# Causal attention beside a GRU recurrence: four key widths (64, 128, 192, 256) instead of two (128, 256)

**Profiler page.** One profiled execution on the slowest core, in us unless ns is written; L12 is line 12 of the kernel. 1 busy time (PEld: TensorE's weight loads), 2 busy tenths in 40 slices (PEclk: granted clock), 3 DMA queues, 4 the chain that ended last, 5 costly groups with the idle time before them and its releaser, 6 DMA issues.

```text
span 851.6 us, 38036 instructions
## 1 busy us (share of the span) xinstructions
PE 747.9 (88%) x12926; PEld 648.3 (76%) x12926; DVE 685.5 (80%) x3700; ACT 463.7 (54%) x1792; POOL 278.2 (33%) x692
## 2 busy tenths in 40 slices
PE   4366999999999999999999999999999999637986
PEld 2134899988999999888888888888899988425344
DVE  3845788888888888888888888888888886847795
ACT  2445366666666666666666666666555555315411
POOL 2330333343343334433333333333333332013430
PEclk9777599999999999999999999999999999765899
DMA  7100000000000000000000000000000000000000
GB/s 251 28 1 2 3 15 12 12 12 12 25 12 12 12 12 12 12 23 5 16 12 12 12 12 12 12 12 0 3 0 0 0 0 2 0 0 1 1 20 31
DMA packets 13185, 13.54 MB, mean 16 GB/s; under 512 B 2300, under 2 KB 12376, under 8 KB 13144
## 3 DMA queue, kind: packets, MB, share of 16 engines
q1 hardware_dynamic: 13144, 13.01, 4.9%
HBM read 11.96 MB, written 1.05 MB: 15 GB/s over the span
## 4 chain that ended last, share of the span: by engine, by line
PE 38%; DVE 37%; issue 11%; ACT 10%; DVEq 1%; DMA 1%; SPq 1%; POOL 0%; ACTq 0%; POOLq 0%
PE bank_R L1266 4%; DVE nsum L860 4%; PE bank_A L1317 4%; DVE hp L860 3%; PE bank_M L1304 3%; PE bank_P L1290 3%; ACT d0n L593 3%; PE bank_Z L1248 3%; DVE Cm L927 3%; DVE d0h L876 3%; PE bank_N L1276 2%; DVE h L860 2%; PE bank_S L1304 2%; DVE hp L888 2%; DVE nmx L914 2%
## 5 line engine op out<-in xcount | busy, mean ns | idle before, releaser
L500 POOL TENSOR_TENSOR qb<-qT,cf 128x128 f32<-128x128 f32 x256 | 119.9, 474 | 136.3 <-DVE hp L888 78.6
L1317 PE MATMUL bank_A<-Cm,pr 128*128 128x64 f32 x768 | 128.6, 276 | 0.3 <-ACT As L614 0.3
L1317 PEld LDWEIGHTS bank_A<-Cm,pr 128*128 128x128 f32 x768 | 106.3, 192 | 17.8 <-DVE Cm L927 1.7
L614 ACT COPY As<-bank_A 128x192 f32<-128x192 f32 (+1 forms) x256 | 87.6, 342 | 31.8 <-PE bank_A L1320 30.5
L860 DVE TENSOR_TENSOR_SCAN nsum<-d0n,bank_N 128x48 f32<-128x48 f32 x256 | 64.4, 252 | 35.8 <-ACT d0n L593 30.2
L1248 PE MATMUL bank_Z<-hp,whp 128*128 128x32 f16 x2048 | 93.0, 184 | 0.0
L1329 PE MATMUL bank_O<-As 128*128 128x64 f32 x512 | 92.3, 262 | 0.4 <-DVE om L932 0.2
L1266 PE MATMUL bank_R<-hp,whp 128*128 128x32 f16 x2192 | 84.6, 182 | 8.3 <-DVE hp L888 5.8
L1276 PE MATMUL bank_N<-hp,whp 128*128 128x16 f16 x2048 | 89.4, 173 | 0.0
L1329 PEld LDWEIGHTS bank_O<-As 128*128 128x128 f32 x512 | 78.4, 193 | 0.7 <-issue 0.7
L1266 PEld LDWEIGHTS bank_R<-hp,whp 128*128 128x128 f16 x2192 | 68.6, 96 | 12.8 <-DVE hp L888 9.2
(11 more groups left out here) (348 smaller groups left out, 2161.1 us busy)
## 6 DMA issues: line engine op xcount, KB each, us to landing
ar_att<-in_L_ffn_wg SPq DMA_DIRECT2D x8, 256.0 KB, 2.6
ar_att<-in_L_ffn_wu SPq DMA_DIRECT2D x8, 256.0 KB, 2.6
ar_att<-in_L_ffn_wd SPq DMA_DIRECT2D x8, 256.0 KB, 2.6
xtb<-in_x SPq DMA_DIRECT2D x4, 256.0 KB, 5.3
out<-ar_v SPq DMA_DIRECT2D x32, 32.0 KB, 1.8
ar_whh<-in_L_cond_W_hh SPq DMA_DIRECT2D x1, 768.0 KB, 4.5
ar_wih<-in_L_cond_W_ih SPq DMA_DIRECT2D x1, 768.0 KB, 7.4
cf<-in_consts SPq DMA_DIRECT2D x1, 571.0 KB, 5.2
```

Source lines behind the costliest of these rows:

```text
L500: g.tensor_tensor(qb[:, n % 4], qT[:, h, :, b].unsqueeze(1).broadcast_to([P, SM, U]), C["qmask"].unsqueeze(2).broadcast_to([P, SM, U]), AL ...
L614: a.copy(As[:, p, 0:w], bA[:, 0:w]).then_inc(at_cp, 1)
L1317: mm(bA[:, c * 64:(c + 1) * 64], pr[:, n % 2, c * P:(c + 1) * P], Cm[:, n % 2], start=True, stop=True)
```

**Timings so far.**

| what | value |
|---|---|
| measured time, median of 3 | 850.9 us (850.67 to 854.31) |
| profiled execution: its own time, its span | 853.61 us, 851.6 us |
| busy over the span: TensorE / its weight loads / VectorE / ScalarE / GpSimd | 747.9 / 648.3 / 685.5 / 463.7 / 278.2 us |
| stretch 300 to 319 us, 128 keys: TensorE, VectorE busy, granted clock | 17.95 us, 16.87 us, 1.00 |
| stretch 451 to 472 us, 256 keys: TensorE, VectorE busy, granted clock | 20.63 us, 17.66 us, 1.00 |
| weight loads of L1266 that waited for VectorE's hp, 100 to 400 us | 30 times, 9.2 us (about 127 steps) |
| weight loads of L1248 that waited for VectorE's hp, 450 to 750 us | 12 times, 2.9 us (some 114 steps) |
| chain that ended last | TensorE 38%, VectorE 37%, issue 11%, ScalarE 10% |

**Computes.**

```python
def cell(h, x):                       # 256 steps, one after the other
    gi, gh = x @ W_ih + b_ih, h @ W_hh + b_hh
    r, z = sigmoid(i_r + h_r), sigmoid(i_z + h_z)
    n = tanh(i_n + r * h_n)
    return (1.0 - z) * n + z * h
# attention on all states s: B = 4, T = 256, D = 256
scores = einsum('bqhd,bkhd->bhqk', q, k) * scale
scores = where(tril, scores, min)     # a query sees keys up to its own time
attn = softmax(scores) @ v            # twice, attn1 - lam * attn2
x = x + rms_norm(attn) @ Wo
x = x + ffn(adaln(x))
```

**Patch.** The width L of an iteration is now 64 in iterations 1 to 8, 128 in 9 to 16, 192 in 17 to 24 and 256 in 25 to 32, with a loop for each width and peeled iterations between them. The mask matmul covers the last 64 keys instead of the last 128. The turn, its transpose, the copy and the mix take as many key rows as the last chunk has (64 or 128). Tests for "the last width" become tests for "over 128 keys", so the packed gates and the turned values start where they did.

```diff
@@ -368,7 +370,7 @@
         def side_by_side(s, L, Lp):
 
-            return L == T and not (Lp == P and s == 0)
+            return L > P and not (Lp <= P and s == 0)
...
             iteration(0, True, 0, 0, None)
-            iteration(1, True, P, 0, None)
-            with eng.Fori(2, HALF + 1) as i:
+            iteration(1, True, G, 0, None)
+            with eng.Fori(2, QUARTER + 1) as i:
+                iteration(i, True, G, G, -2)
+            iteration(QUARTER + 1, True, P, G, -2)
+            with eng.Fori(QUARTER + 2, HALF + 1) as i:
                 iteration(i, True, P, P, -2)
-            iteration(HALF + 1, True, T, P, None)
-            with eng.Fori(HALF + 2, 3 * E + 3) as i:
-                iteration(i, True, T, T, -3)
+            iteration(HALF + 1, True, P + G, P, None)
+            with eng.Fori(HALF + 2, HALF + QUARTER + 1) as i:
+                iteration(i, True, P + G, P + G, -3)
+            iteration(HALF + QUARTER + 1, True, T, P + G, -3)
+            iteration(HALF + QUARTER + 2, True, T, T, -3)
             with eng.Fori(3 * E + 3, NBLK) as i:
                 iteration(i, True, T, T, None)
...
             def turned(v, s, n, L):
-                p, w = n % 2, 64 * (L // P) + P
+                p, w, rows = n % 2, 64 * -(-L // P) + P, min(L, P)
...
-                a.copy(As[:, p, 0:w], bA[:, 0:w]).then_inc(at_cp, 1)
+                a.copy(As[0:rows, p, 0:w], bA[0:rows, 0:w]).then_inc(at_cp, 1)
...
                 mm(bank[:, 0:L], qb[:, n % 4].rearrange("p h q -> p (h q)"), kT[:, h, b, 0:L], start=True, stop=False,
                    skip_group_check=True)
-                mm(bank[:, L - P:L], identb[:], maskb[:, L - P:L], start=False, stop=True,
+                mm(bank[:, L - G:L], identb[:], maskb[:, L - G:L], start=False, stop=True,
                    skip_group_check=True).then_inc(s_mm, 1)
...
-                for c in range(L // P):
-                    mm(bA[:, c * 64:(c + 1) * 64], pr[:, n % 2, c * P:(c + 1) * P], Cm[:, n % 2], start=True,
-                       stop=True)
-                o = 64 * (L // P)
-                nc.tensor.transpose(bA[:, o:o + P], vT[:, h, b, L - P:L], ident).then_inc(at_mm, 1)
+                for c in range(0, L, P):
+                    keys = min(P, L - c)
+                    mm(bA[0:keys, c // 2:c // 2 + 64], pr[:, n % 2, c:c + keys], Cm[:, n % 2], start=True, stop=True)
+                o, keys = 64 * -(-L // P), last_keys(L)
+                nc.tensor.transpose(bA[0:keys, o:o + P], vT[:, h, b, L - keys:L], ident).then_inc(at_mm, 1)
...
-                mm(bO[:, 0:64], As[:, n % 2, w:w + P], As[:, n % 2, w - 64:w], start=(L == P),
+                mm(bO[:, 0:64], As[0:keys, n % 2, w:w + P], As[0:keys, n % 2, w - 64:w], start=(L <= P),
                    stop=True).then_inc(o_mm, 1)
```

More of the change, by code:

```diff
@@ L26 @@
 HALF = NBLK // 2
+QUARTER = NBLK // 4
+G = T // 4
 NT = TOK // P
@@ L394, in schedule, with last_keys @@
             iteration(NBLK + 1, False, 0, T, None)
-        assert HALF - 1 + 3 * E + 1 - HALF == 3 * E
+        assert HALF - 1 + 3 * E + 1 - HALF == 3 * E and HALF + QUARTER + 3 == 3 * E + 3
+        def last_keys(L):
+            return (L - 1) % P + 1
         def g_at(c):
@@ L665, in iteration @@
                         round_weights(v, s, w)
-                    if L == T and Lp == P and 3 <= s < 3 + B:
+                    if L > P and 0 < Lp <= P and 3 <= s < 3 + B:
                         act.wait_ge(v0_mm, s - 2)
@@ L1315, in turn @@
                     pe.wait_ge(v_rdy, v(0))
-                for c in range(L // P):
-                    mm(bA[:, c * 64:(c + 1) * 64], pr[:, n % 2, c * P:(c + 1) * P], Cm[:, n % 2], start=True,
-                       stop=True)
-                o = 64 * (L // P)
-                nc.tensor.transpose(bA[:, o:o + P], vT[:, h, b, L - P:L], ident).then_inc(at_mm, 1)
+                for c in range(0, L, P):
[3 more added lines that the diff above has]
+                nc.tensor.transpose(bA[0:keys, o:o + P], vT[:, h, b, L - keys:L], ident).then_inc(at_mm, 1)
             def mix(v, s, n, L):
                 b, h = at_unit(n)
-                w = 64 * (L // P)
+                w, keys = 64 * -(-L // P), last_keys(L)
                 pe.wait_ge(at_cp, v(s - L_O - 7))
@@ L1366, in iteration @@
                         step(v, s, 32, side_by_side(s, L, Lp))
-                        if L < T:
-                            reset_in(v, s + 1, L == T, side_by_side(s, L, Lp))
+                        if L <= P:
+                            reset_in(v, s + 1, L > P, side_by_side(s, L, Lp))
                     if isinstance(i, int) and i == 0:
@@ L1379, in iteration @@
                         variance(s - 3)
-                    if s == 0 and L == T:
+                    if s == 0 and L > P:
                         if w is not None:
@@ L1383, in iteration @@
                         else:
-                            pe.wait_ge(w_cp, U * (HALF - 1 if Lp == P else 3 * E))
+                            pe.wait_ge(w_cp, U * (HALF - 1 if Lp <= P else 3 * E))
                     if s == 0 and L:
@@ L1388, in iteration @@
                         project(v, range(3, 6))
-                    if L == T and Lp == P:
+                    if L > P and 0 < Lp <= P:
                         if s == 3:
@@ L1401, in iteration @@
                         update_in(v, s + 1)
-                        if L == T:
-                            reset_in(v, s + 1, L == T, side_by_side(s, L, Lp))
+                        if L > P:
+                            reset_in(v, s + 1, L > P, side_by_side(s, L, Lp))
                         candidate_in(v, s + 1)
```

**Effect.** The kernel now needs 9.3% more time.

The changed kernel takes 932.5 us (median of 4, 927.4 to 935.3) against 852.0 us for the kernel before in the same runs: a ratio of 1.093, interval 1.088 to 1.098, so 9% slower where 840 us was forecast. The profiled execution took 930.08 us with a span of 928.3 us; before, the span was 851.6 us.

What follows compares the result with a forecast made beforehand. TensorE's in-order stream was taken to set the pace. Savings of 4.5 us (64 keys), 6.4 (192 keys) and 2.6 (mask), less about 2 us, took 850.9 to 839.4, rounded to 840 us, between 835 and 846.5.

Steps and rivals of the forecast that it cites:

- Step 1: Attention's turn, transpose and mix at 64 keys keep their matmuls and moving columns; 192 keys still take two chunks: no saving.
- nothing else shrinks: Beyond scores, maximum and mask, no work gets smaller: turn, transpose and mix keep matmuls and moving columns at 64 keys.
- Step 2: TensorE's granted clock, 1.00 in the stretches read before the change, carried over to the changed kernel without being argued.
- Step 3: Score matmul on TensorE: 64 keys fewer save 0.07 us at 64 keys and 0.11 at 192, the latter counted as 0.10.
- the maximum: VectorE's maximum over the scores: 64 keys fewer save about 0.067 us, so the loop's other side doesn't give the saving back.
- terms of 0.07 and 0.10 us: Savings per unit in the sum: 64 units at 64 keys, 4.5 us; 64 units at 192 keys, 6.4 us.
- The narrower mask: Mask matmul on TensorE, ahead of a weight load: 0.01 us saved in each of 256 units, 2.6 us in all.
- the sum: Savings of 4.5, 6.4 and 2.6 us against about 2 us of cost: 11.5 us off 850.9.
- Step 4: Strongest rival: cold added loop bodies stall three transitions by 5 us or more each; 857 us; slower by over 0.5%: chance 0.05.
- the way to the other side: Cold added loop bodies stall the recurrence while the chain through hp and two tanh keeps the step's length: 857 us.
- The 2 us that the sum set against the gain: A guessed cost for first passes through added iteration copies and for steps where the state's chain takes over.
- The chance of 0.05 for slower: Probability given to the changed kernel being slower by over 0.5%; faster by over 0.5% got 0.88, within 0.5% 0.07.

**Why the prediction was wrong.**

The forecast was 840 us, 850.9 us less what 64 keys fewer save; the kernel took 932.5 us.

**The cause of the loss.** The change makes half tiles: tiles of 64 weight columns (the turn of the softmax weights and the transpose of the values) and of 64 rows (the mix with the values). With everything else of the change kept but these tiles padded to 128 with zeros, the kernel took 858.1 us, a ratio of 1.003 to the kernel before, instead of 932.5 us, a ratio of 1.093. That is the 9%. The half tiles cost time in two ways: TensorE stalls at each of them, and in the 64-key stage they, together with the narrower scores, hold its clock at half speed, which is the larger part.

**Step 1: "nothing else shrinks", so the half tiles would be free.** This step failed. It counted matmuls and moving columns, found them unchanged, and took the tile's other two sizes to cost nothing. The trace shows that at a half tile the weight load no longer runs under the matmul before it: load and matmul start together (at 200.01, 200.42 and 200.77 us), and so does the first full tile after the 64-row one (201.39 us). At the full clock and with scores of 128 keys in both, the way from the mask to the next tile of the recurrence takes 1.00 us instead of 0.57 us per step. With only the 64-column tiles left half, a step needs 0.13 us more on this way than with full tiles; with only the 64-row tile left half, 0.29 us more. A step has slack, so less than this reaches its length: with half tiles, the scores of before and the full clock an iteration of eight steps took 21.09 us for 18.76, 2.33 us more. In the 192-key stage the same stalls turn a saving into a loss: 21.67 us per iteration, against 20.70 us with full tiles and 21.26 us before.

By the Trainium skill, "TensorEngine Tiling (Array Packing)", section Key Properties, changing the tiling mode drains TensorE. The traces agree as to the stalls on the way into a half tile and behind the 64-row one. They show none on the way back from 64 columns, where a full tile's load starts with the matmul of the half tile before it (both at 148.43 us, with only the 64-column tiles left half), and no run shows that a half tile is such a change of mode.

**Step 2: the granted clock stays at 1.00.** This step was never written as one; the stretches of before had 1.00 and the forecast carried it over. It failed, and it is the larger part of the loss. In the 64-key stage the clock stayed at 0.50 (1.2 of 2.4 GHz) from 80.5 us, ahead of the first iteration, until the stage was nearly over (it rose near 305.8 us), and an iteration took 28.16 us. Of the 9.4 us above the 18.76 us of before, 2.33 us are the half tiles at the full clock. The 7.1 us left (28.16 - 21.09) are what the lower clock costs less the little that narrower scores save. A missed rise at the start isn't the reason: with the first two iterations at 128 keys the clock stood at 1.00 when the narrow units began, and it fell to 0.50 within about an iteration and stayed there, for 907.1 us. Both of the change's reductions push it down. Half tiles with scores of 128 keys let its mean swing between 0.55 and 1.00 per iteration (909.2 us); full tiles with scores of 64 keys let it dip to 0.76 to 0.83 in five iterations; both together keep it at 0.50. Among the kernels with scores of 64 keys, those with the longer way from the mask to the recurrence were granted less in this stage: means of 0.76 to 1.00 per iteration with 0.56 us, 0.77 to 1.00 with 0.69 us, and 0.55 to 0.71 with 0.85 us (iterations 2 to 8). The records call TensorE busy for 28.16 of 28.16 us at 0.50, so a busy TensorE in the records doesn't promise the full clock. In the 192-key stage the same half tiles left it at 1.00.

By the Trainium skill, "TensorE: Matmul & The Clock Gate", Part 1, the low clock is the default and activity releases it. The traces agree as to the two levels.

**Step 3: what 64 keys fewer save.** The mechanism was right, and the sizes came out smaller where they count. The score matmul for 64 keys takes 0.24 us with full tiles (220.92 to 221.16), 0.05 us less than the 0.29 us for 128, where 0.07 was forecast; the one for 192 takes 0.40 us, as forecast; the maximum took 63 and 67 ns less, as forecast. But per step at the full clock only 0.03 us arrived at 64 keys ((18.76 - 18.49) / 8) and 0.07 us at 192 ((21.26 - 20.70) / 8), for terms of 0.07 and 0.10 us. The narrower mask gave nothing, 20.19 us per iteration at 256 keys for 20.16, where 2.6 us in all were counted. So with full tiles and a full clock the sum would have been about 0.27 x 8 + 0.56 x 8 = 6.6 us, not 11.5. The kernel with padded tiles didn't show even that: the clock's dips cost 9.3 us net over iterations 1 to 9 and ate the 5.1 us won in iterations 17 to 25.

**Step 4: the way to the other side.** The kernel did turn out slower, but not for the reason given. Cold passes through the added loops were to cost 5 us or more at each of three transitions. With all the added loops and the tiles padded, the iterations in which the width changes took 18.16, 20.02 and 20.53 us (iterations 9, 17 and 25), for 18.85, 19.81 and 21.24 us before: no stall of that size. The 2 us that the sum set against the gain, for such first passes and for steps where the state's chain takes over, are shown by no run as a term of their own. With the widths 128, 192 and 256 the kernel took 858.5 us, 1.003 of the kernel before, and its 192-key stage accounts for what there is (21.67 us per iteration for 21.26). The chance of 0.05 for slower was far too small, because no rival held what the tile shapes and the clock would do.

**What stays open.** Why the clock falls: because of the time lost in the stalls, or because a half tile counts as less work than a full one. With scores of 64 keys the two go together in every run here, and a kernel with stalls but full tiles wasn't tried. The four runs with only the 64-row tile left half lie in two groups, 896 to 903 us at a granted clock of 0.88 and 0.86, and 926 to 929 us at 0.82; why the same kernel is granted more in one run than in another wasn't settled either. Widths of 128, 192 and 256 keys with full tiles weren't tried; the 5.1 us won in iterations 17 to 25 are an estimate of what they would give.

**What to carry to other kernels.**

When a change cuts a tile to 64 columns or rows between full tiles, look at the shapes and not only at the count of matmuls and moving columns: padded to 128 with zeros, the tiles of this kernel cost no more than before the change, and the half tiles cost 9%. On a kernel whose TensorE sets the pace, read the granted clock of every stage and ask of each saving what it leaves for the clock: here narrower scores on full tiles saved 0.27 us per iteration at the full clock, and the dips that came with them cost 9.3 us net over nine iterations. A price that is read at one clock and one tile shape holds for that clock and that shape.

**What the runs showed that was not expected.**

- The first full tile after the 64-row mix also waits: it began 0.36 us after the mix (282.74 to 283.10), and 0.17 us after a full-tile mix (221.55 to 221.72). After a 64-column tile this isn't so: the full-tile mix began 0.14 us after the transpose (148.43 to 148.57), and 0.11 us after a full-tile transpose (221.44 to 221.55).
- A stage can settle at the low clock for its whole length, 28.16 to 28.19 us per iteration five times in a row at 0.50, with no gap of TensorE in the records.
- The kernel with scores of 64 keys on full tiles and the kernel before, with scores of 128 keys, wait at the same place of the iteration, with nearly the same busy time of TensorE there (1.34 and 1.40 of 2 us). The first lost the clock behind it in five of its iterations 2 to 8, and the second in none.
